# Casts of the gating product moved to ScalarE in all segments, and the last tile turned at its segment's end

## The diff under test

In the three mid segments the cast of `u_f` into `g_h[0]` goes from VectorE to ScalarE, behind the entries that `CAST_AFTER` names. The transposition of the last tile's input, and its two copies out of PSUM, go from behind the third h2 product of segment 0 to behind its down product, on all three engines.

```diff
-            def gated_hi(m):
+            def gated_hi(m, t, kind, prev):
-                act.wait_ge(ff_dve, done("dve", -1, "first", None, FFN_PLAN.index(("up", m, 1))))
+                act.wait_ge(ff_dve, done("dve", t, kind, prev, FFN_PLAN.index(("up", m, 1))))
                 act.activation(g_h[0][:, m, :], u_f[m % 2][:], ACT.Copy).then_inc(uh_ready, 1)
...
             between = {
-                (-1, "gate", 1): [(gated_hi, 0)], (-1, "gate", 2): [(gated_hi, 1)],
-                (-1, "gate", 3): [(gated_hi, 2), (gated_hi, 3), (evacuate_last,)],
-                (0, "h1", 2): [(copy_attnT, NT - 1, B_MID)], (0, "h2", 0): [(ffn_input_hi, 2)], (0, "h2", 2): [(ffn_input_hi, 3)]}
+                (-1, "gate", 3): [(evacuate_last,)],
+                (0, "h1", 2): [(copy_attnT, NT - 1, B_MID)], (0, "h2", 0): [(ffn_input_hi, 2)], (0, "down", 0): [(ffn_input_hi, 3)]}
+            CAST_AFTER = {"first": {("gate", 1): (0,), ("gate", 2): (1,), ("gate", 3): (2, 3)},
+                          "mid": {("gate", 1): (0,), ("h2", 0): (1,), ("gate", 3): (2,), ("h2", 1): (3,)}, "last": {}}
...
+                    for cast in CAST_AFTER[kind].get((stage, m), ()):
+                        gated_hi(cast, t, kind, prev)
                     run_between(between, t, stage, m)
...
-                (0, "up", 2): [(stats_ffn, 3)], (0, "h2", 1): [(norm_ffn, 3)], (0, "h2", 3): [(ffn_input, 3)]}
+                (0, "up", 2): [(stats_ffn, 3)], (0, "h2", 1): [(norm_ffn, 3)], (0, "down", 0): [(ffn_input, 3)]}
...
-                        if kind == "first":
-                            run_between(between, t, stage, m)
-                            continue
-                        dve.wait_ge(ff_dve, done("dve", t, kind, prev, pos))
-                        dve.tensor_copy(g_h[0][:, m, :], u_f[m % 2][:]).then_inc(uh_ready, 1)
...
-                (0, "h2", 0): [(turn_x1, 2, (xTl_ready, 2))], (0, "h2", 2): [(turn_x1, 3, (xTl_ready, 3))]}
+                (0, "h2", 0): [(turn_x1, 2, (xTl_ready, 2))], (0, "down", 0): [(turn_x1, 3, (xTl_ready, 3))]}
```

## The computation

```python
x = x + _layernorm(attention(_layernorm(x)))       # 16 heads, 2048 tokens, width 128
h = silu(tlin(_layernorm(x), w1_w, w1_s)) * tlin(_layernorm(x), w2_w, w2_s)   # "gate" * "up", 128 -> 512
h = gelu(tlin(h, h1_w, h1_s))                       # 512 -> 512
h = gelu(tlin(h, h2_w, h2_s))                       # 512 -> 512
x = x + _layernorm(tlin(h, w3_w, w3_s))             # "down", 512 -> 128
# tlin(x, w, s) = (x @ w.T) * s, w ternary
```

## The kernel as it stood

| what | us |
|---|---|
| time, median of 3 runs (423.4 to 424.2) | 424.13 |
| the profiled execution, its own time | 424.34 |
| its span in the profile | 422.5 |
| TensorE busy (matmuls) | 374.1 |
| VectorE busy | 342.1 |
| ScalarE busy | 329.3 |
| GpSimd busy | 130.5 |
| VectorE's 12 casts of the gating product are in the segments of this stretch | 322.2 to 390.7 |

### One profiled run, no edit

How to read it: one execution, slowest core, us unless ns; L and a number is a source line. 1 busy time by engine, 2 the same in 40 slices (tenths; PEclk the granted TensorE clock), 3 DMA queues, 4 the chain that set the end, 5 groups by cost and what they waited for, 6 DMA issues and landing times. The chain is left out here.

```text
span 422.5 us, 7859 instructions
## 1 busy us (share of the span) xinstructions
PE 374.1 (89%) x2554; PEld 173.7 (41%) x2554; DVE 342.1 (81%) x744; ACT 329.3 (78%) x397; POOL 130.5 (31%) x164
## 2 busy tenths in 40 slices
PE   4997999999999999999999999888689579999980
PEld 2763332322332322332322333323248468787750
DVE  5798987889988899988889988997786946959442
ACT  2267999999899999899999999888775425655550
POOL 4157314234311233510232501120141513637220
PEclk9998999999999999999999999999999969999995
DMA  5156396984610211410121200000000000000000
GB/s 156 29 164 198 101 294 174 275 248 114 186 43 5 59 48 37 112 37 0 40 62 47 75 2 0 2 1 2 3 1 2 0 0 2 25 0 25 2 25 25
DMA packets 18964, 27.67 MB, mean 65 GB/s; under 512 B 4436, under 2 KB 10196, under 8 KB 18932
## 3 DMA queue, kind: packets, MB, share of 16 engines
q0 software_dynamic: 7472, 15.48, 13.4%
q1 hardware_dynamic: 11468, 11.88, 9.9%
HBM read 20.00 MB, written 7.34 MB: 65 GB/s over the span
## 5 line engine op out<-in xcount | busy, mean ns | idle before, releaser
L631 ACT ACTIVATE p_sb<-ps 128x1024 f32<-128x1024 f32 x272 | 253.4, 1097 | 14.0 <-PE ps L1074 13.8
L1095 PE MATMUL ps<-p_sb,v_quad 128*9 128x512 f32 (+3 forms) x1280 | 144.6, 534 | 8.9 <-DVE p_sb L802 4.9
L802 DVE TENSOR_SCALAR p_sb<-p_sb 128x1024 f32<-128x1024 f32 x192 | 128.6, 696 | 17.2 <-ACT p_sb L631 16.9
L1074 PE MATMUL ps<-q_st,k_st 48*128 48x512 f32 (+3 forms) x640 | 113.6, 424 | 6.7 <-ACT p_sb L631 4.0
L1074 PEld LDWEIGHTS ps<-q_st,k_st 48*128 48x128 f32 x640 | 52.0, 185 | 111.6 <-ACT p_sb L631 95.4
L486 POOL DMA_DIRECT2D k_st<-k_parts x64 | 39.5, 633 | 54.6 <-PE ps L1074 45.3
L811 DVE SCALAR_TENSOR_TENSOR p_sb<-p_sb,msk 128x512 f32<-128x512 f32 (+1 forms) x80 | 47.1, 589 | 8.2 <-ACT p_sb L631 8.0
L472 POOL TENSOR_TENSOR rstd<-var_eps,neg_half 128x4 f32<-128x4 f32 x14 | 18.1, 1293 | 107.7 <-DVE var_eps L704 107.4
L683 ACT ACTIVATE gf<-ps,sc_sb 128x512 f32<-128x512 f32 x32 | 22.1, 690 | 32.6 <-PE ps L1175 32.6
L1095 PEld LDWEIGHTS ps<-p_sb,v_quad 128*9 128x9 f32 x1280 | 20.8, 89 | 56.7 <-issue 36.3
L478 POOL DMA_DIRECT2D q_st<-q_parts x32 | 23.8, 779 | 64.0 <-PE ps L1074 48.9
(11 more groups left out here) (114 smaller groups left out, 379.5 us busy)
## 6 DMA issues: line engine op xcount, KB each, us to landing
k_st<-k_parts POOLq DMA_DIRECT2D x64, 96.0 KB, 2.6
q_st<-q_parts POOLq DMA_DIRECT2D x32, 192.0 KB, 3.7
q_parts<-part SPq DMA_DIRECT2D x32, 64.0 KB
k_parts<-part SPq DMA_DIRECT2D x32, 64.0 KB
w_hi<-in_h POOLq DMA_DIRECT2D x1, 2048.0 KB, 14.8
w_all<-in_h SPq DMA_DIRECT2D x1, 2048.0 KB, 18.1
x_sb<-in_x SPq DMA_DIRECT2D x4, 256.0 KB, 3.9
q_parts<-part SPq DMA_DIRECT2D x32, 32.0 KB
```

Source lines behind the costliest of these rows:

```text
L631: act.activation(p_sb[:, s % PBUF, 2 * half:2 * half + 2, :], ps[:, slot:slot + 2, :], ACT.Exp, scale=SCALE).then_inc(exp_done, 1)
L802: i = dve.tensor_scalar(p, p, LO, HI, ALU.max, ALU.min)
L1074: i = pe.matmul(ps[:, 2 * slot + bank, first:first + TILE - c0], k_st[rows, kb // NB, key:key + 128], q_st[rows, t, hp * TILE + c0:(hp + 1 ...
L1095: i = pe.matmul(ps[32 * head:32 * head + VW, B_ACC + t % 2, c0:], v_quad[:, kb, head, :], p_sb[:, s % PBUF, 2 * unit + bank, first:first + ...
```

## Timing with the edit

Faster: a run takes 1.5% less time than it did.

The changed kernel takes 417.69 us (median of 4, 416.71 to 418.14) against 424.16 us before in the same comparison: a ratio of 0.9845, 95% interval 0.9825 to 0.9865, or 6.5 us less.

What follows compares the result with a forecast made beforehand. The prediction took TensorE to bound the feed-forward part (busy 21.67 of 22.01 us in segment 1). Segment 0's 6 us less about 0.5 for the clock, plus 1.2, gave about 6.7 us less: 417.4 us, range 414.5 to 420.7.

Steps and rivals of the forecast that it cites:

- the low part of the last gating product would come at about the same time: Segment 0: TensorE's next wait, for this low part, was expected to end at about 339.21 us, as before the change.
- The reason given: Segment 0's last low part: VectorE is rid of its casts, but ScalarE's take 0.63 us each and queue behind GELUs.
- down end when VectorE delivered its last operand: Segment 0: VectorE should deliver down's last operand near 341.1 us, so down ends near 341.8 us.
- Some 6 us for segment 0 at the full clock: Segment 0: transposition ends near 342.4 us, where down ended at 348.5; about 4.5 us if holes lower the clock.
- The 0.5 us that the prediction took off for the clock: Segment 0: about 0.5 us taken off the 6 us gain, since remaining holes might still bring the clock down.
- The 1.2 us in segments 1 and 2: Gain from shorter TensorE waits there: 0.4 to 1 us a segment, some 1.2 us in both.
- The two waits: TensorE in segments 1 and 2: at h1's end for GpSimd's low part, and a smaller one for VectorE's banks.
- ScalarE has room for four casts, 2.5 us: Segment 1: ScalarE is busy 13.15 of 22.01 us, so four casts, 2.5 us, fit.
- The way in which it could have ended slower: Mid segments: ScalarE waits for products before GELUs, h2's parts reach down some 1.5 us late; about 426 us; slower 0.03.

## Looking back

### Why the prediction was right

The prediction was 417.4 us (414.5 to 420.7), the measured time 417.69. Its direction, its range and its main mechanism held: TensorE's long wait in segment 0 was filled with work that didn't need the awaited tile. One term was too small, the gain in segments 1 and 2, and two reasons on the way did not hold.

The main cause of the outcome is segment 0, 5.99 of the 7.93 us that the three mid segments lost in the profiled execution. TensorE had stood there for 7.07 us, waiting for the last tile's normalised input; with the transposition behind down, h2 of block 3 and three quarters of h1 went into the hole and TensorE waited 2.73 us for the last low part. It is the move that does this: with the move alone, casts left on VectorE, the wait was 2.79 us and the kernel took 420.11 us (ratio 0.9902); with the casts alone the wait was 7.16 us and the time 422.34 us (0.9967).

That the low part of the last gating product would come at about the same time was right as far as it mattered: h1 went on 17.37 us after the segment's first gate (340.60 - 323.23), and the forecast put it at 16.92 (339.21 - 322.29). The reason given, a VectorE rid of its casts against slower casts in ScalarE's queue, was half wrong. ScalarE's casts, in their place behind GELUs, made GpSimd's root later and VectorE idle for 1.40 us, so freeing VectorE of casts won nothing in this segment: with TensorE's remaining hole filled with unused matmuls, so that the clock was full in both, it took 22.13 us with the casts on ScalarE and 21.94 with them on VectorE. The prediction also had down end when VectorE delivered its last operand. It didn't wait for it: down ran without a gap from 341.16 to 343.05, 19.82 us after the first gate, and the forecast was 19.51 (341.8 - 322.29).

Some 6 us for segment 0 at the full clock was right, with 5.99. Of these about 3.6 us are waiting (28.11 before, 24.50 with the move alone, both with the low clock behind the hole) and about 2.4 are clock (24.50 to 22.12). The hole that remains is one behind which the clock may or may not fall. In the profiled execution with the move alone it fell, and segment 0 took 24.50 us; with ten filler matmuls in the hole it held, at 21.94 us, and the median went from 420.11 to 418.73. The Trainium skill, "TensorE: Matmul & The Clock Gate", section "What's actually happening", says that the clock is gated by how busy TensorE has recently been; the pair with and without fillers agrees, 1.00 against 0.86 of the full clock. The 0.5 us that the prediction took off for the clock has no measured counterpart of its own: fillers in the changed kernel brought its median from 417.69 to 416.53, 1.2 us, with overlapping intervals.

The 1.2 us in segments 1 and 2 are the term that was mis-sized: it was 1.94. The two waits were named rightly, but both cost about half a microsecond a segment, near the upper end of the 0.4 to 1 us that the prediction gave them together. In the kernel before, the starts of TensorE around the wait for the low part lose 0.47 us beyond the usual spacing (367.50 to 368.43), and those around h2 of block 1, which needs the bank that the second gating product frees, lose 0.50 (359.73 to 360.94). VectorE made that product behind the first cast, which took 0.79 us beside GpSimd instead of 0.43. Both losses are gone in the changed kernel. With only the first two of four casts on ScalarE the period was 21.21 us, so these two bring 0.81 of 0.97 us.

That ScalarE has room for four casts, 2.5 us, was right: its busy time in segment 1 went from 13.15 to 15.53 us and TensorE had no idle time there. The way in which it could have ended slower, h2's parts late at down, did not come about in any segment.

The 7.93 us are less in the time, 6.5. In the profiled executions segment 0 began 0.94 us later after the change, with a granted clock of 0.83 in place of 1.00 from 303 to 313 us, before any changed instruction. The same stretch had 1.00 with two of the four casts moved, 0.83 with the move alone and 0.66 with the move alone and fillers, so it goes with the execution. That the forecast of 6.7 us came within 0.3 of the measured 6.5 is therefore partly luck: 0.7 us too little in segments 1 and 2 stood against a start and a clock that differ between executions.

### What to carry to other kernels

When an engine that takes its work in order stands at one wait, look for what is behind the wait and doesn't need it: here 24 matmuls did not need the awaited tile, and with 8 of them put ahead segment 0 took 26.41 us, with all 24 it took 22.12 (about half of that difference was the low clock). Price a hole in TensorE's work with the clock that follows it; a few unused matmuls in a short hole are a cheap test of that. And look at an operation's longest duration, not its median: a cast of 0.43 us took 1.25 beside GpSimd, and moving the two slow casts, which were also the first two, brought 0.81 of the 0.97 us that moving all four did.

### What the runs showed of the hardware

- With the move alone, a hole of 3.18 us between matmul starts (336.79 to 339.97) was followed by the lower granted clock. With the whole change one of 3.13 us (337.47 to 340.60) was not, nor was one of 3.17 us (336.23 to 339.40) with two of the four casts moved. These are one execution of each, so what decides it is open. Matmuls of 512 columns are 0.43 us apart at the lower level and 0.23 at the full one; the low stretch cost 2.56 us in that execution, nearly as much as the hole itself.
- A cast of 128x512 took 0.43 us on VectorE by itself, 0.79 and 1.25 us when GpSimd had begun an operation first, and 0.63 us on ScalarE.
- Executions of one and the same kernel differ: with two casts moved, one took 416.73 us at a granted clock of 0.986 over the whole execution, the others 418.61 to 419.28 us at 0.966 to 0.975.
